# Conditioned attention: projection matmuls placed by one table, and the output work of GpSimd moved to other steps

## The edit

One table, `PROJECTED`, now says where each part of a fill is issued: at the start, in the middle or at the end of a step. Fills 3 to 9 (8 and 9 are the two output projections) each put their first six passes at the end of an even step, the next three in the middle and the last three at the end of the even step two later. The evacuations have a table of their own and stand in the following odd step. Of GpSimd, the residual additions, norms and output norm move to later steps; the output norm's second part for the second tile moves from step 31 to steps 1 and 3 of the next iteration (`finish_late`).

```diff
-PAIR_STAGE = {0: (0, 0), 2: (1, 0), 4: (2, 0), 5: (2, 1), 7: (3, 0), 8: (3, 1), 10: (4, 0), 11: (4, 1),
-              13: (5, 0), 14: (5, 1), 16: (6, 0), 17: (6, 1), 19: (7, 0), 20: (7, 1)}
-OUT_STAGE = {21: (0, 1), 22: (0, 2), 25: (1, 1), 26: (1, 2)}
-PIECES = (range(0, 2), range(2, 6))
-LN_STEP = {5: 0, 9: 1}
-OUT_STATS_STEP = {25: 0, 29: 1}
+PROJECTED = {(0, "start"): [(0, 0, 0, 6)], (1, "start"): [(1, 0, 0, 6)],
+             (2, "mid"): [(2, 0, 0, 6)], (2, "end"): [(2, 1, 0, 6)]}
+for _fill in range(3, 10):
+    PROJECTED[4 * _fill - 8, "end"] = [(_fill, 0, 0, 6)]
+    PROJECTED[4 * _fill - 6, "mid"] = [(_fill, 1, 0, 3)]
+    PROJECTED[4 * _fill - 6, "end"] = [(_fill, 1, 3, 6)]
+EVACUATED = {0: 0, 1: 1, 2: 3, 3: 7, 4: 11, 5: 15, 6: 19, 7: 23, 8: 27, 9: 31}
+LN_STEP = {5: 0, 7: 1}
+OUT_STATS_STEP = {28: 0, 31: 1}
 
-RESIDUAL_STEP = {3: 0, 4: 1}
+LATE_STEP = {1: 0, 3: 1}
 NORM_SCALE_STEP = {7: 0, 11: 1}
-NORM_GAIN_STEP = {8: 0, 12: 1}
-OUT_NORM_STEP = {15: 0, 16: 1}
-OUT_LOW_STEP = {19: 0, 20: 1}
-OUT_SCALE_STEP = {27: 0, 31: 1}
-OUT_FINISH_STEP = {28: 0, 31: 1}
+NORM_GAIN_STEP = {9: 0, 13: 1}
+RESIDUAL_STEP = {15: 0, 16: 1}
+OUT_NORM_STEP = {17: 0, 19: 1}
+OUT_LOW_STEP = {21: 0, 23: 1}
+OUT_SCALE_STEP = {29: 0}
+OUT_FINISH_STEP = {31: 0}
 
-V_STORE_STEP = {22: 0, 24: 1}
+V_STORE_STEP = {21: 0, 25: 1}
-OUT_HIGH_STEP = {17: 0, 18: 1}
+OUT_HIGH_STEP = {19: 0, 21: 1}
...
+                        project("start")
                         for use in uses[:1]:
                             a_item(*use)
...
                             turned_scores(*after, 0)
-                        piece(step - 1, 1)
+                        project("mid")
                         for use in uses[1:]:
                             a_item(*use)
...
-                        piece(step, 0)
+                        project("end")
...
+                    if fill in (0, 1):
+                        tile_high(i + LEAD, fill)
                     exps(i, step)
...
-                        if tiles and evacuated(PAIR_STAGE, step - 1) in (2, 3, 4, 5):
-                            take(i + LEAD, evacuated(PAIR_STAGE, step - 1))
+                        fill = TAKEN_AT.get(step)
                         ring(uses[:1])
+                        if tiles and fill in (0, 1):
+                            take(i + LEAD, fill)
                         ring(uses[1:])
                         if split and k == 3:
                             max_negated(*split, A_LEAD + 17 * (4 * i + s) + 7)
-                        fill = evacuated(PAIR_STAGE, step)
-                        if tiles and fill in (0, 1, 6, 7):
+                        if tiles and fill in range(2, 8):
                             take(i + LEAD, fill)
...
-                        if outs and step - 1 in OUT_STAGE and OUT_STAGE[step - 1][1] == 2:
-                            out_sum(pair, OUT_STAGE[step - 1][0])
+                        if outs and fill in (8, 9):
+                            out_sum(pair, fill - 8)
...
+            def finish_late(pair, part):
+
+                count = 10 * pair + 5 + ONE
+                if part == 0:
+                    out_scale(pair, 1, count)
+                else:
+                    out_finish(pair, 1, count)
...
+                    if outs and late and step in LATE_STEP:
+                        finish_late(pair - 1, LATE_STEP[step])
...
+            for part in range(2):
+                finish_late(END - 1, part)
             residual(END, 0)
```

More of the change, by code:

```diff
@@ L275, in evacuated @@
             return stage[0] if stage and (stage[1] == 1 or stage[0] < 2) else None
+        TAKEN_AT = {step: fill for fill, step in EVACUATED.items()}
         W_BANK = [ps_st[:, 0, :], ps_st[:, 1, :], ps_st[:, 2, :], ps_s[:]]
@@ L512, in iteration @@
                         if tiles:
-                            for fill in range(2, 6):
-                                if evacuated(PAIR_STAGE, step - 2) == fill:
-                                    store_rows(i + LEAD, fill)
+                            fill = TAKEN_AT.get(step - 1)
+                            if fill in (2, 3, 4, 5):
+                                store_rows(i + LEAD, fill)
                             if step in V_STORE_STEP:
@@ L594, in _, with stage @@
                     mm.then_inc(mod_ready, 1)
-            def stage(pair, fill, part, lead=False, piece=None):
+            def stage(pair, fill, part, lead=False, lo=0, hi=6):
                 bank = bank_of(fill, lead)
[L600 to L604, removed]
+                if part == 0 and lo == 0:
                     before = LEAD_BEFORE[fill] if lead else fill - 1
@@ L614, in stage @@
                     return
-                if fill == 2 and part == 0 and piece != 1:
+                if fill == 2 and part == 0 and lo == 0:
                     pe.wait_ge(tile_ev, 8 * pair + 2 + PAIR_BEFORE)
@@ L620, in stage @@
                     w, chunk = (fill - 2) // 2, 2 * (fill % 2) + part
-                    for n in [n for p in passes for n in (2 * p, 2 * p + 1)]:
+                    for n in range(2 * lo, 2 * hi):
                         d, (lp, rp) = n // 3, SPLIT[n % 3]
@@ L627, in stage, with out_part @@
                     tokens = slice((fill - 6) * 128, (fill - 5) * 128)
-                    mm = split_product(bank, hT_s[:, :, :, tokens], wqkv_s[:, :, 2], [6 * part + p for p in passes])
-                if part == 1 and ends:
+                    mm = split_product(bank, hT_s[:, :, :, tokens], wqkv_s[:, :, 2], range(6 * part + lo, 6 * part + hi))
+                if part == 1 and hi == 6:
                     mm.then_inc(tile_mm, 1)
-            def out_part(pair, a, k, end=False, piece=None):
+            def out_part(pair, a, part, end=False, lo=0, hi=6):
                 P = 2 * pair + a
-                passes = range(6) if piece is None else PIECES[piece]
-                if k == 1 and piece != 1:
+                if part == 0 and lo == 0:
                     pe.wait_ge(out_lo, P + 1 + OUT_BEFORE)
                     pe.wait_ge(out_summed, P - (1 if end else 0) + ONE)
-                mm = split_product(projected_bank(a, end), oT_s[:, a], wp_s[:], [6 * (k - 1) + p for p in passes])
-                if k == 2 and piece != 0:
+                mm = split_product(projected_bank(a, end), oT_s[:, a], wp_s[:], range(6 * part + lo, 6 * part + hi))
+                if part == 1 and hi == 6:
                     mm.then_inc(out_projected, 1)
@@ L731, in iteration, with project @@
                         uses = ring_uses(i, s, k, last)
[L733 to L747, removed]
+                        def project(at):
+                            for fill, part, lo, hi in PROJECTED.get((step, at), ()):
+                                if fill < 8 and tiles:
+                                    if fill == 0 and outs:
+                                        pe.wait_ge(out_summed, 2 * pair + ONE)
+                                    stage(i + LEAD, fill, part, lo=lo, hi=hi)
+                                elif fill >= 8 and outs:
+                                    if (fill, part, lo) == (8, 0, 0):
+                                        pe.wait_ge(tile_ev, 8 * (i + LEAD + 1 if tiles else PAIRS) + PAIR_BEFORE)
+                                    out_part(pair, fill - 8, part, lo=lo, hi=hi)
+                        project("start")
                         for use in uses[:1]:
@@ L790, in _ @@
                 for a in range(2):
-                    for k in (1, 2):
-                        out_part(m, a, k, end=True)
+                    for part in range(2):
+                        out_part(m, a, part, end=True)
         @block.scalar
@@ L874, in iteration @@
                     s, k = step // 8, step % 8
-                    fill = evacuated(PAIR_STAGE, step)
+                    fill = TAKEN_AT.get(step) if tiles else None
                     if first and step == 2:
@@ L884, in iteration @@
                         take_sums(4 * i + s - 1, (s + 3) % 4)
-                    if tiles and fill is not None and fill < 6:
+                    if fill in (2, 3, 4, 5):
                         tile_high(i + LEAD, fill)
@@ L1260, in _, with iteration @@
                 norm(LEAD, a)
-            def iteration(i, tiles, norms, outs, first=False):
+            def finish_late(pair, part):
[4 more added lines that the diff above has]
+                    out_finish(pair, 1, count)
+            def iteration(i, tiles, norms, outs, first=False, late=True):
                 pair = i - FIRST_OUTS
@@ L1292, in _ @@
                 iteration(i, True, True, False)
-            with pool.Fori(FIRST_OUTS, LAST_TILES - 1) as i:
+            iteration(FIRST_OUTS, True, True, True, late=False)
+            with pool.Fori(FIRST_OUTS + 1, LAST_TILES - 1) as i:
                 iteration(i, True, True, True)
```

## The program it belongs to

```python
def _sln(hidden, w, ...):                    # layer norm, then gain and bias from the condition
    ln = (h - mean) / sqrt(var + 1e-5) * ln_g + ln_b
    return (w @ Wg.T + bg)[:, None, :] * ln + (w @ Wb.T + bb)[:, None, :]

h = _sln(hidden, w, ...)
qkv = (h @ Wqkv.T + bqkv).reshape(B, N, heads, hd, 3)
energy = einsum('bhqd,bhkd->bhqk', q, k)
att = softmax(energy, axis=-1) / D ** 0.5
out = einsum('bhqk,bhkd->bhqd', att, v)      # moved back to B x N x D
h1 = out @ Wp.T + bp + hidden
return _sln(h1, w, ...) + h1
```

## Where the time went without the edit

| | before |
|---|---|
| median of 3 runs | 1612.67 us (1603.67 to 1615.07) |
| profiled execution, its own time | 1614.84 us |
| its span | 1613.1 us |
| granted TensorE clock, mean | 0.939 |
| TensorE matmul busy | 1430.1 us (89%) |
| GpSimd busy | 1030.2 us (64%) |
| VectorE busy | 929.8 us (58%) |
| ScalarE busy | 720.5 us (45%) |

### Its profile

The page is one execution under the profiler, slowest core; times in us unless marked ns, Lnnn a source line. Parts: engine busy times, 40 slices in busy tenths (PEclk is TensorE's granted clock), DMA queues, the critical chain, the costliest instruction groups (busy, mean ns, idle before and its releaser), DMA issues.

```text
span 1613.1 us, 35372 instructions
## 1 busy us (share of the span) xinstructions
PE 1430.1 (89%) x10804; PEld 901.2 (56%) x10804; DVE 929.8 (58%) x1633; ACT 720.5 (45%) x1370; POOL 1030.2 (64%) x779
## 2 busy tenths in 40 slices
PE   6998999999999989898998989899889898989433
PEld 4886656565656656565655656565444444444222
DVE  4337666666666655656565665656565655655045
ACT  3222454545454544444454454454545454545200
POOL 2442656565556685867667685857676767677647
PEclk8999999999999999999999999999998999999766
DMA  6568433333335354344534344253323232321142
GB/s 211 171 181 206 115 99 101 95 101 91 96 91 144 75 143 112 110 120 117 138 85 130 93 113 129 73 145 93 94 80 92 79 92 79 92 79 48 43 117 82
DMA packets 219736, 175.61 MB, mean 109 GB/s; under 512 B 106740, under 2 KB 189684, under 8 KB 219672
## 3 DMA queue, kind: packets, MB, share of 16 engines
q1 hardware_dynamic: 217368, 167.46, 38.7%
q0 software_dynamic: 2304, 7.34, 1.2%
HBM read 114.87 MB, written 59.05 MB: 108 GB/s over the span
## 4 chain that ended last, share of the span: by engine, by line
PE 35%; issue 26%; POOL 24%; POOLq 7%; DVE 4%; DMA 3%; SPq 1%; ACT 1%; DVEq 0%; ACTq 0%
POOL p L1247 9%; PE ps_a L659 7%; PE ps_o L690 6%; PE ps_st L673 5%; POOLq L1170 4%; PE ps_w L623 4%; PE ps_s L703 4%; PE ps_w L566 3%; PE ps_st L623 3%; DVE half_max L1046 2%; POOL y_t L1225 2%; POOL y_t L1227 2%; POOL oT_s L1201 2%; POOL y_t L1219 2%; POOLq L1172 2%
## 5 line engine op out<-in xcount | busy, mean ns | idle before, releaser
L1046 DVE TENSOR_REDUCE half_max<-ps_a 128x1 f32<-128x512 f32 x1024 | 675.8, 688 | 512.5 <-PE ps_a L659 505.1
L1247 POOL TENSOR_TENSOR p<-p 128x1024 f32<-128x1024 f32 x256 | 609.6, 2384 | 411.6 <-PE ps_o L690 410.9
L858 ACT ACTIVATE p<-ps_st 128x512 f32<-128x512 f32 x1024 | 578.1, 597 | 547.2 <-PE ps_st L673 494.7
L659 PE MATMUL ps_a<-k_stack,q_stack 96*128 96x512 f32 x1024 | 457.6, 452 | 27.6 <-DVEq L1058 11.0
L673 PE MATMUL ps_st<-q_stack,k_stack 98*128 98x512 f32 x1024 | 418.2, 412 | 17.5 <-DMA q_stack<-max_rows 12.0
L659 PEld LDWEIGHTS ps_a<-k_stack,q_stack 96*128 96x128 f32 x1024 | 197.2, 194 | 210.4 <-DVE half_max L1046 96.4
L690 PE MATMUL ps_o<-p,v_head 128*32 128x256 f32 x4096 | 289.2, 403 | 0.0
L673 PEld LDWEIGHTS ps_st<-q_stack,k_stack 98*128 98x128 f32 x1024 | 200.5, 196 | 48.7 <-issue 13.5
L703 PE MATMUL ps_s<-p,root_s 128*1 128x256 f32 x2048 | 163.5, 391 | 52.2 <-POOL p L1247 52.2
L690 PEld LDWEIGHTS ps_o<-p,v_head 128*32 128x32 f32 x4096 | 138.7, 115 | 105.1 <-issue 16.5
L623 PEld LDWEIGHTS ps_w<-hT_s,wqkv_s 128*128 128x128 f32 x1056 | 150.1, 194 | 35.3 <-issue 21.7
(11 more groups left out here) (98 smaller groups left out, 961.5 us busy)
## 6 DMA issues: line engine op xcount, KB each, us to landing
qk_scratch<-qkT_s SPq DMA_DIRECT2D x108, 256.0 KB, 2.4
q_stack<-qk_scratch SPq DMA_DIRECT2D x192, 128.0 KB, 2.8
k_stack<-qk_scratch SPq DMA_DIRECT2D x192, 128.0 KB, 3.0
x_tile<-in_x SPq DMA_DIRECT2D x32, 256.0 KB, 5.2
gq_s<-gain_bias_scratch SPq DMA_DIRECT2D x16, 512.0 KB, 4.4
v_scratch<-v_parts SPq DMA_DIRECT2D x32, 256.0 KB, 3.1
v_head<-v_scratch SPq DMA_DIRECT2D x64, 128.0 KB, 2.1
att_scratch<-o_stage SPq DMA_DIRECT2D x256, 32.0 KB, 1.5
```

The lines of the kernel that those rows point to most:

```text
L659: pe.matmul(ps_a[:, parity, :], q_stack[0:96, s, t * 128:(t + 1) * 128], k_stack[0:96, s, half * 512:(half + 1) * 512], start=True, stop=T ...
L858: nc.scalar.activation(p32[:, k, e * 512:(e + 1) * 512], ps_st[:, ST_BANK[2 * k + e], :], ACT.Exp).then_inc(exp_done, 1)
L1046: V.tensor_reduce(half_max[:, s % 2, item:item + 1], ps_a[:, parity, :], AX.X, ALU.max).then_inc(a_used, 1)
L1247: G.tensor_tensor(p32[:, 2 * j + 1, :], p32[:, 2 * j, :], p32[:, 2 * j + 1, :], ALU.add).then_inc(pair_added, 1)
```

## On the chip

The edit saved 3.9% of the run time.

The changed kernel takes 1546.8 us, the median of 4 runs (1544.6 to 1550.8), against 1610.7 us of the kernel before beside it: a ratio of 0.961, 95% interval 0.957 to 0.965. It is 64 us faster, where 45 us was forecast. The profiled execution took 1545.4 us.

What follows compares the result with a forecast made beforehand. The prediction took TensorE to bound the iterations, with waits for added pairs as the missing time. From 1612.7 us it took 42 for those waits and 3 for evener steps, giving 1568 us, range 1545 to 1594.

Steps and rivals of the forecast that it cites:

- The main cause: At the end of iterations with output work, GpSimd's 7.5 us lump delays pair additions; 42 of TensorE's 52.2 us waiting go.
- Cut in two and spread, an addition is held back by less than it has time for: At iteration ends, split output work holds an addition back about 4 us, less than the two or three steps available.
- Evenness: Half a fill in each even step, against a burst in each odd one, evens the steps out and wins 3 us.
- The feared cost: VectorE's evacuations behind the reductions make TensorE wait 0.45 us at some 112 fills, costing 50 us: 1618 us.
- The sum: For the whole kernel, 1612.7 us less 42 for the pair waits and 3 for evener steps gives 1568 us.

## Looking back

### Why the prediction was right, and where it missed

**The main cause: right, and it needs two moves.** The prediction read that GpSimd's output norm stands in one lump ahead of a pair's addition, and that TensorE's wait for added pairs is what is missing. It was to lose 42 of its 52.2 us and lost 40.4 (to 11.8): 34.2 us in the iterations, where 5.3 us stay in those without input projections, as was said, and 6.2 of 12.7 us in the tail. With the lump put back into the changed kernel the time was 1596 us, 0.991 of the kernel before, and 1625 us where the first tile's finish stood right before it.

**"Cut in two and spread, an addition is held back by less than it has time for": this step failed.** It credited the spread alone with the whole 42 us. With the spread alone the kernel took 1586.7 us, and in the fastest of its runs TensorE still waited 36.6 us. The steps at the iteration's end are too short for additions and output work together. With the two output projections also moved three steps later, into those steps, the wait was 15.0 us and the time 1550.5 us, in ratio all of the measured gain (0.961 of the kernel before). These two moves together, by which GpSimd's work no longer holds up the additions, are the main cause of the 64 us. The prediction had counted the moved projections as evenness worth 3 us.

**The term that was missing: the clock.** The prediction took the gain as idle time. Of the 62.1 us that the iterations lost, 42.3 were matmul busy time, and an estimated 34.3 of them are the clock's: half of the 68.6 us by which the time at half clock fell (102.0 to 33.4 us in the iterations). That is read from the traces; no run changed the clock alone. Two iterations of the kernel before with the same matmuls show the size: 86.7 us without the wait for a pair and 92.3 us with it, 3.8 us of wait and 1.8 us of slower matmuls. But the wait for a pair is beside 44.4 of the 102.0 us only. Another 30.7 us stood behind a wait of 0.95 us for VectorE, once in each of iterations 1 to 9. In iterations 0 to 3 TensorE waits 3.8 us for VectorE's queue in both kernels, in 4 waits of up to 1.0 us before and in 12 of up to 0.4 us after, and behind the short ones the clock did not fall. Eight kernels were profiled, four with the old input fills and four with the new ones; in iterations 1 to 3 the clock fell in three of the old and in none of the new. So the table of fills probably won this part, some 15 us if half of the time counts, but it isn't certain: the fourth kernel with the old fills, that with the output work spread and nothing else, kept the full clock and took 319.2 us for iterations 0 to 3, against 325.3 before and 317.2 after.

**Evenness, priced at 3 us, is worth more.** The other 8.0 us of busy time fit the evener placing of the input fills. In iterations 4 to 10, with 6.8 us at half clock in either, matmuls were busy 582.2 us with the old fills and 573.3 us with the new, both with the output work spread, the output projections late and no wait for a row of maxima; the iterations took 600.7 and 589.9 us.

**The other missing term: a longer wait.** TensorE waited 24.3 us for rows of maxima instead of 12.0. Of the 12.3 us more, 11.8 are in iterations 4 to 10, where there was no such wait. The table of fills brought them: a fill's store now stands ahead of the row's in SyncE's list, so that the row's was issued 2.8 us after the row was ready instead of 1.8, and TensorE came for it some 5.0 us after it was ready instead of 5.4 to 7.0. Shorter iterations did not: with the table and the lump they took 622 us from 4 to 10 and the wait was 23.1 us in all, with the old input fills 600 us and 12.8. Ahead of both stores stood the loads of the output norm; with them issued two steps later the changed kernel took 1512.6 us, 34 us less, the old half of the wait included. Between the profiled runs of the two lie 30.5 us, 21.4 of idle time and 9.1 of matmul busy time (1388.2 to 1379.1), and half clock in the iterations fell from 33.4 to 13.7 us.

**The feared cost hardly came.** Evacuations behind the reductions were to hold up the fills by 0.45 us each, 50 us in all. TensorE's wait for a reduction is 6.6 us in all, 5.8 before, and its wait for VectorE's queue 14.9 us, 11.0 before; the fills' own wait for an evacuation, 1.8 us before, is gone.

**The sum** came out at 45 us for 64. Between the profiled runs, 69 us apart, it was 40.4 less waiting for pairs, 13 given back in other waits (12.3 of them for the row), and 42.0 us of busy time, of which the prediction had at most 3. Two missing terms of opposite sign kept 1546.8 us just inside the range, near its lower end. That was luck: without the waits for the row the time is 1512.6 us, far below it.

### What to carry to other kernels

Work of a helping engine must be judged by the time that the bounding engine's steps give it: spread it, and put the bounding engine's free work into the same steps. Here the spread alone won 1.5%, moved projections without it at most 0.9%, both together 3.9%. To an idle gap of TensorE add the slower matmuls that follow it in the rows (3.8 us of wait, 1.8 us more), and look for the short gaps too: one of 0.95 us stood ahead of nine such stretches. After a gain, look at once at what the issuing queue does ahead of the next small store: one step number was worth 34 us more.

### What the runs showed of the hardware

Short waits can be followed by a fall of the clock, and the same wait need not be. In the kernel before, a gap of 0.95 us in step 13 stands ahead of a stretch at half clock in iterations 1 to 9. In iteration 8 it is this one, and the window behind it, with its clock of 0.50:

```profile
883.18 0.50 PE L659 MATMUL ps_a<-k_stack,q_stack 96*128 96x512 f32 x1 [0.95 <-DVEq L1058]
```

```profile
884.10:887.40 3.30, 3.30 (x29) 1.86 (x22) 0.48 (x1) 0.82 (x2) 0.90 (x1) 0.50 0.71 178
```

In iterations 0 to 3 of that kernel the mean clock is 0.98; with only GpSimd's work spread, the same gap in the same iterations had the clock at 1.00 in the profiled run. The five runs of that kernel lay between 1573.9 and 1588.8 us, at mean clocks of 0.960 to 0.951, the fastest at the highest. The Trainium skill (TensorE: Matmul & The Clock Gate, HAM oscillation — how this bites in real kernels) tells of waits for DMA that lower the clock; here waits of 0.95 us for VectorE's side and 2.3 us for a DMA were followed by such a fall, and one of 1.17 us for the same DMA was not.

GpSimd's order is what the lump rests on: it began the second tile's norm at 935.27 and came to the next addition at 942.77, after all the work that stands between them. That its queue is a strict first-in, first-out one is stated by the Trainium skill (PSUM — Partial Sum Buffer, Engine vs sequencer instructions), and the trace agrees.
